# Graph-network kernel: the narrow passes fetch every source row by one-hot matmuls, in groups of 14 edge columns instead of 28

### Which function is being tuned?

```python
def _L0_gnn_ref(x, edge_weight, src, dst):
    m = jnp.tanh(x[src] * edge_weight[:, None])
    return jax.ops.segment_sum(m, dst, num_segments=x.shape[0])

def _L2_gnn_ref(inputs, timestamp, W, b, src, dst):
    msg = inputs[src] * timestamp
    h = jax.ops.segment_max(msg, dst, num_segments=inputs.shape[0])
    return h @ W.T + b

def _gin_conv(x, src, dst, eps, wa, ba, wb, bb, n_nodes):
    agg = jax.ops.segment_sum(x[src], dst, num_segments=n_nodes)
    h = (1.0 + eps) * x + agg
    return jax.nn.relu(h @ wa + ba) @ wb + bb

x = _layernorm(x + _L0_gnn_ref(x, edge_weight, src, dst))
x = _layernorm(x + _L1_gnn_ref(x, edge_attr_16, ...))      # attention
x = _layernorm(x + _L2_gnn_ref(x, edge_weight1, ...))
x = _layernorm(x + _L3_gnn_ref(x, edge_index, ...))        # relu(_gin_conv), then _gin_conv
```

### Which lines change?

Groups are now U = 14 columns, all of them fetched by TensorE (A = 0), so a pass has NG = 112 groups in place of 56, each with 294 matmuls. GpSimd's row fetches, and the loads of their indices, are gone. The matmuls of a group stand in a loop of their own on TensorE, of 7 iterations with two columns (42 matmuls) each, with addresses that depend on the loop counter. Each column now has a PSUM slot of 128 words, and the masking is one instruction of 1568 elements in place of four. The edge weights are loaded once for each pass. The first pass counts once for each of 50 slices (NS), not twice for each of 56, and takes the difference of neighbouring counts. Some tiles share memory that had their own.

```diff
 N, E, D = 6250, 200000, 16
-U = 28
+U = 14
 R = 14
+TB = 2
+RB = R // TB
 A = U - R
 G = 7
 K = -(-E // (P * 2 * U)) * 2 * U
...
 NG = K // U
 AG = K // G
+SL = (NB + 1) // 2
+NS = 2 * SL
 DD = D * D
 TW = 2 * DD
 BIG = 1e38
...
+        slot = [ps[:, 4 * s:4 * s + 4, :].rearrange("p b (t c) -> p (b t) c", c=P) for s in range(2)]
...
         s_sp = sem("s_sp")
+        s_pe = sem("s_pe")
...
 
-                def load(g, s):
-                    sp.dma_start(sidx[:, s, :], src[:, bass.ds(g * U, U)]).then_inc(q["idx"][s], 16)
-                    if n < 2:
-                        sp.dma_start(wts[:, s, :], (ew, ew1)[n][:, bass.ds(g * U, U)]).then_inc(q["w"][s], 16)
-
                 def load_quot(g, s):
                     sp.dma_start(quot[:, s, :], quot_tab.rearrange("k q -> (k q)")[bass.ds((g * U + A) * P, R * P)]
                                  .partition_broadcast(P)).then_inc(q["quot"][s], 16)
 
-                def round_(j, more, more_quot):
+                def round_(j, more_first, more_second):
                     for s in range(2):
                         sp.wait_ge(q["run"][s], done + j + 1)
                         sp.sem_inc(s_sp, 1)
                         sp.dma_start(table[:, bass.ds((2 * j + s) * (U * D), U * D)],
                                      run[:, s].rearrange("p u c -> p (u c)")).then_inc(q["put"][s], 16)
-                        if more:
-                            load(2 * j + 2 + s, s)
-                        if more_quot or (more and s == 0):
+                        if (more_first, more_second)[s]:
                             sp.wait_ge(q["hot"][1 - s], done + j + 1 + s)
                             sp.sem_inc(s_sp, 1)
                             load_quot(2 * j + 3 + s, 1 - s)
 
-                for s in range(2):
-                    load(s, s)
+                if n < 2:
+                    sp.dma_start(wts, (ew, ew1)[n]).then_inc(s_wts, 16)
                 if n == 0:
                     sp.wait_ge(s_quots, 16)
                 for s in range(2):
...
                 q, done = narrow, n * HALF
-                used = q["mul"] if n < 2 else q["run"]
-
-                def round_(j, first):
+                def round_(j, first, slice_):
                     for s in range(2):
-                        pool.wait_ge(q["idx"][s], 16 * (done + j + 1))
-                        if not first:
-                            pool.wait_ge(used[s], done + j)
-                        pool.sem_inc(s_pool, 1)
-                        for u in range(A):
-                            gather(msg[:, s, u, :], table, sidx[:, s, u:u + 1]).then_inc(q["got"][s], 16)
-                        if n == 0:
+                        if slice_:
                             pool.wait_ge(s_pidx[s], j + 1)
                             pool.sem_inc(s_pool, 1)
                             gather(slices[:, s, :], dst, pring[:, s:s + 1]).then_inc(s_slice[s], 16)
 
                 if n == 0:
-                    round_(0, True)
-                with pool.Fori(1 if n == 0 else 0, HALF) as j:
-                    round_(j, False)
+                    round_(0, True, True)
+                    with pool.Fori(1, SL) as j:
+                        round_(j, False, True)
                 if n == 0:
                     pool.wait_ge(s_idxr, 1)
                 for s in range(2):
...
                         pe.wait_ge(q["read"][s], done + j)
-                    for t in range(R):
-                        for m in range(Q):
-                            for part in range(3):
-                                last = nc.tensor.matmul(
-                                    ps[:, 4 * s + t // PB, (t % PB) * QW:(t % PB + 1) * QW].rearrange("p (q c) -> p q c", c=D),
-                                    hot[s][:, m, t * P:(t + 1) * P], parts[:, m * Q:(m + 1) * Q, part, :],
-                                    start=m == 0 and part == 0, stop=m == Q - 1 and part == 2)
-                    last.then_inc(q["pick"][s], 1)
+                    pe.sem_inc(s_pe, 1)
+                    with pe.Fori(0, R // TB) as b:
+                        for i in range(TB):
+                            for m in range(Q):
+                                for part in range(3):
+                                    last = nc.tensor.matmul(
+                                        slot[s][:, bass.ds(b * TB + i, 1), 0:QW].rearrange("p a (q c) -> p (a q) c", c=D),
+                                        hot[s][:, m, bass.ds((b * TB + i) * P, P)], parts[:, m * Q:(m + 1) * Q, part, :],
+                                        start=m == 0 and part == 0, stop=m == Q - 1 and part == 2)
+                        last.then_inc(q["pick"][s], 1)
 
                 if n == 0:
                     for s in range(2):
...
                     if not first:
-                        dve.wait_ge(q["pick"][s], done + j)
+                        dve.wait_ge(q["pick"][s], (done + j) * RB)
                     for m in range(Q):
                         last = v.tensor_scalar(hot[s][:, m, :], quot[:, s, :], count[:, 0, m:m + 1], None, ALU.is_equal)
                     last.then_inc(q["hot"][s], 1)
...
-                    dve.wait_ge(q["pick"][s], done + j + 1)
-                    for b in range(-(-R // PB)):
-                        steps = min(PB, R - b * PB)
-                        last = tt(picked[:, b * PB:b * PB + steps],
-                                  ps[:, 4 * s + b, 0:steps * QW].rearrange("p (r q c) -> p r q c", q=Q, c=D),
-                                  amask[:, b * PB:b * PB + steps].unsqueeze(3).to_broadcast([P, steps, Q, D]), ALU.mult)
-                    last.then_inc(q["read"][s], 1)
+                    dve.wait_ge(q["pick"][s], (done + j + 1) * RB)
+                    tt(picked, slot[s][:, 0:R, 0:QW].rearrange("p r (q c) -> p r q c", c=D),
+                       amask[:].unsqueeze(3).to_broadcast([P, R, Q, D]), ALU.mult).then_inc(q["read"][s], 1)
                     dve.wait_ge(q["read"][s], done + j + 1)
                     hold(v.tensor_reduce(msg[:, s, A:U, :], picked.rearrange("p r q c -> p r c q"), AX.X, ALU.add))
 
-                def round_(j, more, first):
+                def round_(j, more, first, slice_=False, next_=False):
                     loop_start()
                     for s in range(2):
                         g = 2 * j + s
...
                         hold(v.tensor_copy(mring[:, s, :], mask[:, bass.ds(g * U, U)]))
-                        dve.wait_ge(q["got"][s], (done + j + 1) * (16 * A))
                         values = msg
                         if n < 2:
-                            dve.wait_ge(q["w"][s], 16 * (done + j + 1))
-                            tt(val[:, s], msg[:, s], wts[:, s, :].unsqueeze(2).to_broadcast([P, U, D]),
+                            tt(val[:, s], msg[:, s], wts[:, bass.ds(g * U, U)].unsqueeze(2).to_broadcast([P, U, D]),
                                ALU.mult).then_inc(q["mul"][s], 1)
                             values = val
 
...
                                                         ALU.add if most else ALU.mult, ALU.max if most else ALU.add)
                         last.then_inc(q["run"][s], 1)
                         dve.wait_ge(q["run"][s], done + j + 1)
-                        if n == 0:
+                        if slice_:
                             dve.wait_ge(s_slice[s], 16 * (j + 1))
-                            node = nid[:, bass.ds(g, 1)]
-                            hold(v.tensor_scalar(junk[:], slices[:, s, :], node, 0.0, ALU.is_le, ALU.add,
+                            hold(v.tensor_scalar(junk[:], slices[:, s, :], nid[:, bass.ds(g, 1)], 0.0, ALU.is_le, ALU.add,
                                                  accum_out=cle[:, bass.ds(g, 1)]))
-                            hold(v.tensor_scalar(junk[:], slices[:, s, :], node, 0.0, ALU.is_lt, ALU.add,
-                                                 accum_out=clt[:, bass.ds(g, 1)]))
-                            if more:
+                            if next_:
                                 next_slice(g + 2, s)
 
+                if n < 2:
+                    dve.wait_ge(s_wts, 16 * (n + 1))
                 link(v.memset(run[:, 1, U - 1, :], 0.0))
                 one_hots(0, 0, n == 0)
                 if n == 0:
-                    round_(0, True, True)
-                with dve.Fori(1 if n == 0 else 0, HALF - 1) as j:
-                    round_(j, True, False)
+                    round_(0, True, True, True, True)
+                    with dve.Fori(1, SL - 1) as j:
+                        round_(j, True, False, True, True)
+                    round_(SL - 1, True, False, True)
+                    with dve.Fori(SL, HALF - 1) as j:
+                        round_(j, True, False)
+                else:
+                    with dve.Fori(0, HALF - 1) as j:
+                        round_(j, True, False)
                 round_(HALF - 1, False, False)
                 if n == 0:
```

(57 more changed lines are left out.)

### What does the profiler show before the change?

The page is one execution under the profiler, slowest core; times in us unless marked ns, Lnnn a source line. Parts: engine busy times, 40 slices in busy tenths (PEclk is TensorE's granted clock), DMA queues, the critical chain, the costliest instruction groups (busy, mean ns, idle before and its releaser), DMA issues.

```text
span 8963.3 us, 198172 instructions
## 1 busy us (share of the span) xinstructions
PE 6131.8 (68%) x80111; PEld 5893.7 (66%) x80111; DVE 7153.4 (80%) x13409; ACT 2044.7 (23%) x2824; POOL 7003.5 (78%) x5079
## 2 busy tenths in 40 slices
PE   5888836666666666666666660788858888488884
PEld 5888835555555555555555550788858888488884
DVE  7999959999999999999999995777747767477774
ACT  0000024444444444444444442000000000000000
POOL 5777768888888888888888885677776777677775
PEclk8999967777777777777777775899979999799997
DMA  3333313333333333333333332121211222122111
GB/s 86 86 85 86 85 50 112 115 110 111 111 115 110 111 111 116 111 111 111 116 111 111 111 117 87 46 45 46 47 28 46 47 45 46 24 50 47 46 46 23
DMA packets 794205, 721.33 MB, mean 80 GB/s; under 512 B 216528, under 2 KB 753936, under 8 KB 794096
## 3 DMA queue, kind: packets, MB, share of 16 engines
q1 hardware_dynamic: 619088, 619.16, 21.7%
q0 software_dynamic: 170064, 98.99, 7.1%
q10 hardware_dynamic: 5008, 2.59, 0.1%
HBM read 225.81 MB, written 497.71 MB: 81 GB/s over the span
## 4 chain that ended last, share of the span: by engine, by line
POOL 54%; issue 27%; DVE 11%; PE 4%; DMA 2%; ACT 1%; POOLq 0%; DVEq 0%; SPq 0%; ACTq 0%
POOL hsrc L429 29%; POOL msg L429 22%; PE ps L698 4%; DVE run L1000 2%; POOL got L429 2%; DVE msg L978 1%; DVE wide_buf L963 1%; DVE st L963 1%; DVE dbuf L809 1%; DVE junk L1009 1%; DVE junk L1007 1%; POOL wide_buf L429 1%; DMA sidx<-src_sorted 1%; DMA msg<-feat,sidx 1%; POOL st L429 0%
## 5 line engine op out<-in xcount | busy, mean ns | idle before, releaser
L429 POOL DMA_INDIRECT hsrc<-feat,aidx x1568 | 3599.9, 2296 | 563.1 <-issue 544.0
L429 POOL DMA_INDIRECT msg<-feat,sidx x2352 | 2267.6, 964 | 836.3 <-issue 734.1
L737 PE MATMUL ps<-idm,z 128*102 128x128 f32 x4704 | 1056.7, 347 | 1613.6 <-DVE z L809 1413.0
L698 PE MATMUL ps<-parts,wide_buf 128*128 128x112 bf16 x32928 | 1742.8, 219 | 544.6 <-DVE wide_buf L963 544.6
L698 PEld LDWEIGHTS ps<-parts,wide_buf 128*128 128x128 bf16 x32928 | 1725.6, 102 | 562.5 <-issue 463.2
L753 PE MATMUL ps<-wsb,zT 102*128 102x192 f32 (+1 forms) x9408 | 1980.4, 358 | 0.0
L698 PE MATMUL ps<-parts,st 128*128 128x112 bf16 x32928 | 1721.0, 218 | 283.0 <-DVE st L963 283.0
L698 PEld LDWEIGHTS ps<-parts,st 128*128 128x128 bf16 x32928 | 1703.6, 101 | 299.3 <-DVE st L963 299.3
L753 PEld LDWEIGHTS ps<-wsb,zT 102*128 102x128 f32 x9408 | 1869.1, 230 | 18.9
L737 PEld LDWEIGHTS ps<-idm,z 128*102 128x102 f32 x4704 | 670.3, 163 | 1792.6 <-issue 1454.5
L614 ACT ACTIVATE zT<-ps 102x384 f32<-102x384 f32 x1568 | 769.9, 491 | 1719.3 <-PE ps L737 1719.3
(11 more groups left out here) (212 smaller groups left out, 4244.1 us busy)
## 6 DMA issues: line engine op xcount, KB each, us to landing
state_tab<-st SPq DMA_DIRECT2D x448, 896.0 KB, 5.3
dbuf<-quot_tab SPq DMA_DIRECT2D x224, 448.0 KB
run_tab<-run SPq DMA_DIRECT2D x224, 224.0 KB
msg<-feat,sidx POOLq DMA_INDIRECT x2352
top_tab<-smax SPq DMA_DIRECT2D x224, 128.0 KB
hsrc<-feat,aidx POOLq DMA_INDIRECT x1568, 3.4
efs<-in_ef SPq DMA_DIRECT2D x224, 59.5 KB, 1.9
msg<-in_x,sidx POOLq DMA_INDIRECT x784
```

The source lines that it names most:

```text
L429: return pool.indirect_dma_start(dest, None, table, rows_at(idx))
L698: last = nc.tensor.matmul(ps[:, 4 * s + t // PB, (t % PB) * QW:(t % PB + 1) * QW].rearrange("p (q c) -> p q c", c=D), hot[s][:, m, t * P:( ...
L737: last = nc.tensor.transpose(ps[0:CW, G, c * P:(c + 1) * P], z[:, s, k, FROM[c] * F:FROM[c] * F + CW], idm[:])
```

### How fast was the old version?

| | |
|---|---|
| time, median of 3 runs | 8966.13 us (8963.08 to 8972.68) |
| the profiled execution | 8965.09 us, span 8963.3 us |
| TensorE matmul busy | 6131.8 us (68%), 80111 instructions |
| VectorE busy | 7153.4 us (80%), 13409 instructions |
| GpSimd busy | 7003.5 us (78%), 5079 instructions |
| ScalarE busy | 2044.7 us (23%) |
| mean granted TensorE clock | 0.832 of full speed |

### What did the forecast say?

TensorE was to become the bound at 15.4 us a group: passes 2 to 4 add 2184 us and the first pass 704 us to 8966, near 11850 us; 80% range 11500 to 13200, slower 0.98.

### What happened to the run time?

The edit cost 39.3% of the run time.

The changed kernel takes 12491.36 us (median; 12488.14 to 12493.43), the kernel before 8967.84 us beside it: 1.393 times as long, 95% interval 1.391 to 1.394, or 3524 us more. The profiled execution has a span of 12487.4 us.

A forecast was written before the change was run, and what follows sets the result against it.

The forecast's parts named there:

- That the gathers bound the narrow passes before: Narrow passes before the change: GpSimd's row gathers were the chain of waits; VectorE waited 4.46 us, a group took 17.8 us.
- That TensorE becomes the bound, with VectorE behind it at about 13 us a group: Changed kernel's groups: TensorE bounds nearly back to back at 14.6 to 16 us; VectorE needs about 13 us.
- The matmuls at 14.6 us a group: TensorE's 294 matmuls in each group: they take 14.63 us at the least.
- 0.8 us a group for the turns of the new loop: TensorE's new inner loop: seven turns and computed addresses get 0.8 us within 15.4 us a group; the widest term.
- 16.2 us for a group in which VectorE also counts: First pass: 50 counting groups take about 16.2 us each, the other 62 take 15.4; the pass grows by 704 us.
- The worse case, 20 us a group at 1 us for each turn: Likelier miss, upward: at 1 us for each loop turn, a group takes about 20 us and the total 14000 us.

### Why was the prediction right in its direction, and where its sum was off?

The main cause of the outcome: TensorE has to do the 294 matmuls of a group 112 times a pass instead of 56, and nothing that went away was worth as much. (A group is what one round of the loop over the edges works on: 28 columns before, 14 now; in both TensorE fetches 14 of them.) With TensorE's inner loop written out, so that in the main the doubled work and the gathers' absence are left, the changed kernel took 11470 us. That is 2502 us above the kernel before, of the 3524 us in all. The other 1022 us are the loop.

- **That the gathers bound the narrow passes before.** Right. Without them, and with nothing in their place (half of the fetched columns stay zero), the kernel before took 8399 us, 0.937 times as long; a group fell from 17.8 to 14.46 us. But that is also all that they were worth: 568 us in the launch, because TensorE with 14.5 us was next behind them. A removal of gathers that adds 14.45 us of TensorE for every 14 columns could not pay.
- **That TensorE becomes the bound, with VectorE behind it at about 13 us a group.** Right. In the changed kernel VectorE waited 4.1 to 4.6 us a group for TensorE in the last pass. With a third of the matmuls and no loop VectorE was the bound, at 12.6 us a group, and the kernel still took 10805 us, 1.205 times the kernel before. So even a TensorE of a third of the work would not have saved the change: twice the groups double VectorE's one-hots (4.26 us), masking (1.79 us) and reduction (2.85 us) and its 16 scans, whose cost barely depends on the columns: 2.53 us for 14 columns, 2.97 us for 28.
- **The matmuls at 14.6 us a group.** Right: 14.45 us back to back, written out.
- **0.8 us a group for the turns of the new loop.** This step failed in its size. The loops cost 2.5 us (16.92 less 14.45): a group took 16.92 us where 15.4 were forecast. Over three passes that is 336 x 1.52 = 511 us. In the first pass, where VectorE, which counts node ends in 50 groups, was to hold these at 16.2 us and TensorE the others at 15.4, all groups took about 16.9, another 50 x 0.7 + 62 x 1.5 = 128 us. The two give 639 of the 641 us between 12491 and 11850. The range, drawn up to 13200 for this very term, held the time.
- **16.2 us for a group in which VectorE also counts.** Right as a limit of VectorE, though the loop hid it: with the loop written out such a group took 16.0 us, and TensorE waited 1.2 to 1.4 us in it for VectorE.
- **The worse case, 20 us a group at 1 us for each turn.** It is added wrongly: seven turns of 1 us on 14.6 us give 21.6 us. The forecast does not use it.
- **Why the turns cost that much.** I took the loop as idle time added to the matmuls. It is a stream of work of its own, in the sequencer that issues TensorE's instructions, and that stream is the longer one. With one of the three parts multiplied and the loop kept, the kernel took 12506 us, as long as with all three: a turn took 2.31 us with 14 matmuls and with 42, at a granted clock of 1.00 and of 0.50 alike. In both kernels the trace has 13 register operations for the addresses in such a turn, most of them 124 ns apart, and 0.559 us at its end, from the loop's first control instruction to the next weight load. The 42 weight loads, at 49.2 ns each, need 2.07 us. So the loop loses 0.25 us in each turn, and 0.33 us in the other buffer, where a turn has one such operation more and takes 2.40 us. Seven turns make 2.0 us a group on average; the rest of the 2.5 us is idle time at the change of buffers. With one column a turn in place of two, seven more turns cost 2.3 us a group.

For the branch alone the Trainium skill, "Advanced Engine Details and Errata", section "Control Flow Timing", gives about 108 ns for a compare and branch. The trace has one in each turn and records it with 208 ns, so that the measured time counts here, and it is less than half of the 0.559 us at the end of a turn.

The Trainium skill, "TensorE: Matmul & The Clock Gate", section "Step-by-step: what each phase is for", says that a hardware decoder can take matmuls and weight loads without the sequencer's own code. That agrees with the trace, in which 28 matmuls fewer left the times of the sequencer's own instructions in a turn as they were; no run here shows the decoder itself.

- **That the loop was no matter before.** The prediction did not speak of it, and it shows what hides what: the same loop alone on the kernel before gave 8980 us, 1.0005 times the kernel before (0.9996 to 1.0015). A group's 16.1 us of TensorE in one buffer and 16.6 us in the other fit under its 17.7 us of gathers. The cost of 1022 us came up only when the engine that carries it became the bound.
- **What stayed open.** No loop with constant addresses was run, so how much shorter a turn gets when its address operations alone go is not measured.

### What carries over to other kernels?

Before work is moved from the engine that bounds to another, price two things from one group's stretch of the trace: how far behind the next engine is (here 3.3 of 17.8 us) and what the move adds to it (here 14.45 us); the first is the most that the move can give, the second what it costs. Halving a group to make room doubles everything that is paid by the group, on every engine, so price the second-busiest engine too. A hardware loop with computed addresses has a length of its own, from its turns and its address operations (here 2.31 us a turn); where the matmuls inside it take less (2.07 us), it is priced by that length and not by them. It was free only where its engine had slack.

### What did the runs show of the hardware that was not expected?

- A turn of TensorE's loop had the same length, 2.31 us, for 14 and for 42 matmuls, and for both levels of the clock. On the other buffer a turn of the same loop was 2.40 us in both kernels, with 14 register operations at the matmuls' line in place of 13.
- The register operations ahead of matmuls came mostly 124 ns apart, three matmuls with their weight loads took 148 ns, and the end of a turn 0.559 us. So the sequencer ran ahead of the weight loads within a turn, by 0.24 us at its end, and that hid less than half of the turn's end.
- With 14 matmuls a turn the granted clock was 1.00 in the first pass and 0.50 (1.2 GHz) through all of passes 2 to 4, after the attention stage, although the instructions were the same; the time did not change, as the array was not the bound.
- VectorE's one-hot comparisons took 713 ns on average in one buffer and 708 ns in the other before, and 683 and 682 ns in the kernel without the gathers, that is 4% less, with nothing changed in them. The timeline of the last pass has 4.46 and 4.26 us for seven. The Trainium skill, "SBUF — State Buffer", section "Who interferes with whom", says that VectorE in a two-port mode, which such a comparison can enter, and GpSimd block each other at a shared port; the runs agree in sign, and the difference was only 0.2 us a group here. That it came from this port is not shown.
